# Turning only the raw pieces of W_up in the opening of an AdaLN and FFN kernel, and forming T1 to T4 from turned pieces

**Trace summary.** The page is one execution under the profiler, slowest core; times in us unless marked ns, Lnnn a source line. Parts: engine busy times, 40 slices in busy tenths (PEclk is TensorE's granted clock), DMA queues, the critical chain, the costliest instruction groups (busy, mean ns, idle before and its releaser), DMA issues.

```text
span 430.5 us, 8609 instructions
## 1 busy us (share of the span) xinstructions
PE 424.8 (99%) x2937; PEld 396.7 (92%) x2938; DVE 358.1 (83%) x648; ACT 191.5 (44%) x302; POOL 117.5 (27%) x92
## 2 busy tenths in 40 slices
PE   8999999999999999999999999999999999999997
PEld 7989999999999999999999999999999999999996
DVE  3998489697979979797997979799797989979773
ACT  4873463362625336262543636254263625426220
POOL 4971040503205050220505023050502305050230
DMA  7930140402214041230503123050312305031202
GB/s 266 350 57 3 48 151 24 151 33 90 96 41 154 24 129 41 90 105 32 163 24 124 46 78 117 24 171 24 122 49 72 123 24 171 24 122 49 80 19 97
DMA packets 18583, 38.85 MB, mean 90 GB/s; under 512 B 5095, under 2 KB 5351, under 8 KB 18571
## 3 DMA queue, kind: packets, MB, share of 16 engines
q1 hardware_dynamic: 14336, 23.86, 15.8%
q10 hardware_dynamic: 4234, 14.83, 11.4%
HBM read 21.91 MB, written 16.78 MB: 90 GB/s over the span
## 4 chain that ended last, share of the span: by engine, by line
PE 93%; ACT 3%; DMA 2%; DVE 1%; SPq 0%; issue 0%; DVEq 0%
PE bank_x L680 23%; PE bank_y L680 23%; PE bank_c L680 20%; PE y_ps L620 11%; PE bank_b L680 10%; DMA w_raw<-in_L_ffn_W_up_dram 2%; PE bank_x L686 1%; PE bank_y L686 1%; PE bank_b L686 1%; PE bank_c L686 1%; PE y_ps L628 1%; ACT w_s L493 1%; ACT w_a L493 1%; PE bank_y L717 1%; PE bank_y L663 1%; PE bank_c L695 1%
## 5 line engine op out<-in xcount | busy, mean ns | idle before, releaser
L286 POOL TENSOR_TENSOR s_sum<-a 128x512 f32<-128x512 f32 x15 | 19.5, 1301 | 283.3 <-DVE a L868 264.8
L432 ACT ACTIVATE x_hl<-x_sb 64x1024 fp32r<-64x1024 f32 x56 | 59.1, 1055 | 34.0 <-DMA out_dram<-x_sb 29.4
L863 DVE TENSOR_TENSOR x_hl<-x_sb,x_hl 64x1024 fp32r<-64x1024 f32 x56 | 68.4, 1221 | 1.7
L436 ACT ACTIVATE y_small<-y_ps 128x512 f32<-128x512 f32 x56 | 33.5, 598 | 57.7 <-PE y_ps L620 57.7
L620 PE MATMUL y_ps<-cond_hl,x_hl 128*128 x448 | 58.1, 273 | 0.0
L620 PEld LDWEIGHTS y_ps<-cond_hl,x_hl 128*128 128x128 f32 x448 | 54.7, 191 | 1.5
L680 PE MATMUL bank_x<-w_a,hl_a 128*128 128x256 f32 (+1 forms) x408 | 54.2, 288 | 0.0
L680 PEld LDWEIGHTS bank_x<-w_a,hl_a 128*128 128x128 f32 x408 | 52.9, 188 | 0.4
L868 DVE TENSOR_TENSOR a<-y_ps,y_small 128x512 f32<-128x512 f32 x56 | 38.5, 687 | 16.7 <-ACT y_small L436 16.7
L680 PE MATMUL bank_y<-w_s,hl_s 128*128 128x292 f32 (+1 forms) x384 | 51.6, 290 | 0.0
L680 PE MATMUL bank_x<-w_s,hl_s 128*128 128x292 f32 (+1 forms) x384 | 51.5, 290 | 0.0
(11 more groups left out here) (120 smaller groups left out, 566.0 us busy)
## 6 DMA issues: line engine op xcount, KB each, us to landing
out_dram<-x_sb SPq DMA_DIRECT2D x63, 256.0 KB, 2.0
x_sb<-in_x_dram ACTq DMA_DIRECT2D x28, 512.0 KB, 3.7
w_raw<-in_L_ffn_W_up_dram SPq DMA_DIRECT2D x8, 512.0 KB, 7.5
x_sb<-in_x_dram SPq DMA_DIRECT2D x4, 512.0 KB, 8.8
cond_sb<-in_L_cond_weights_dram SPq DMA_DIRECT2D x2, 256.0 KB, 10.1
out_dram<-x_sb SPq DMA_DIRECT2D x2, 128.0 KB, 1.9
router_sb<-in_L_ffn_lora_A_dram ACTq DMA_DIRECT2D x1, 128.0 KB
lora_b_sb<-in_L_ffn_lora_B_dram SPq DMA_DIRECT2D x1, 128.0 KB, 7.8
```

Of the source, the lines that this page charges most:

```text
L286: eng.tensor_tensor(s1_sum[:, :], a21[:, :], a22[:, :], ALU.add).then_inc(s1_added, 1)
L432: act.activation(x_hl[rows, t, b, :], x_sb[rows, 2 * par + t, :], ACT.Copy).then_inc(x_high, 1)
L436: act.activation(y_small[:, :].rearrange("q (g d) -> q g d", d=D), halves_of(y_ps)[:, :, 1, :], ACT.Copy).then_inc(y_small_out, 1)
L863: dve.tensor_tensor(x_hl[other, t, b, :], x_sb[rows, 2 * par + t, :], x_hl[rows, t, b, :].bitcast(fp32), ALU.subtract).then_inc(x_low, 1)
```

**Old kernel.**

| | before |
|---|---|
| time, median of 3 | 432.45 us (432.19 to 432.79) |
| span of the profiled execution | 430.5 us |
| TensorE busy | 424.8 us (99%) |
| VectorE busy | 358.1 us (83%) |
| ScalarE busy | 191.5 us (44%) |
| GpSimd busy | 117.5 us (27%) |
| DMA | 38.85 MB, mean 90 GB/s |

**Computes.**

```python
y = einsum('bct,bcd->bdt', x, cond_weights[index])       # one 64x64 matrix per sample
logits = y_flat @ gate_w.T + expert_bias
top1 = argmax(logits)                                     # one of 4 experts
base = einsum('bth,oh->bto', y, W_up)                     # W_up is 1024 x 1024
z = einsum('nh,erh->ner', y_flat, lora_A)                 # rank 8
delta = einsum('ner,ehr->neh', z, lora_B)                 # only the chosen expert's is kept
out = x + base + delta
```

**Change tried.** Only B11, B21, B12 and B22 are turned: 16 turns of weights, in another order, with other banks. ScalarE copies each turned B12 to SBUF. VectorE forms T1 and T3 from that copy and a PSUM bank, T2 = B22 - T1 and T4 = B21 - T2 from a bank and a sum in SBUF. ScalarE rounds each T from SBUF, and VectorE (7 of 16) or GpSimd (9 of 16) takes the remainder. The copies and sums lie where cond_hl and x_hl are written later. Stage semaphores for each piece replace the counters of turns. The loads of W_up come in the order 0, 4, 1, 5, 2, 6, 3, 7 in place of 6, 7, 3, 4, 2, 0, 5, 1. GpSimd takes over three remainders of operands of block 0 and the low part of lora_B; VectorE's two subtractions for lora_B go. The products of block 0 come in the order a11, a12, s1, s2, s4, s3, a22 (before: a11, s1, s2, a12, s3, s4, a22), and the y products (2,0) and (2,1) ahead of them. The period of blocks 1 to 15 is the same. Of the lists of orders, mainly the new side is shown:

```diff
+        b12_sb = early.enter_context(nc.sbuf_tensor("b12_sb", [P, OH, BANK], fp32))
+        t_sb = early.enter_context(nc.sbuf_tensor("t_sb", [P, 2, OH, BANK], fp32))
...
+        WEIGHT_OF = {"b11": "a11", "b21": "a12", "b22": "s4", 1: "s1", 2: "s2", 3: "s3", 4: "a22"}
...
+        FIRST_Y = [(0, 0), (0, 1), (1, 1), (1, 0), (2, 0), (2, 1), (3, 0), (3, 1)]
...
+        def t_slot(k, c):
+            return b12_sb[:, c, :] if k == 2 else t_sb[:, 1 if k == 3 else 0, c, :]
...
+        def low_sum(eng, k, c):
+            eng.wait_ge(t_stage[k][c], HIGH)
+            eng.tensor_tensor(turn_target(WEIGHT_OF[k], c, 1), by_k(t_slot(k, c)),
+                              turn_target(WEIGHT_OF[k], c, 0).bitcast(fp32), ALU.subtract).then_inc(t_stage[k][c], 1)
...
+            load_w_up(0)
+            load_w_up(4)
+            load_w_up(1)
+            load_w_up(5)
             sp.dma_start(lora_b_sb[:, :, :, :], lora_b.rearrange("e (p j) r -> p e j r", p=P)).then_inc(lora_b_loaded, 16)
...
             load_first_cond(0)
             sp.dma_start(x_sb[:, 0, :], x_pairs[0]).then_inc(x_loaded[0], 16)
             load_w_up(2)
...
+            load_w_up(6)
             load_first_cond(1)
             sp.dma_start(x_sb[:, 1, :], x_pairs[1]).then_inc(x_loaded[1], 16)
+            load_w_up(3)
+            load_w_up(7)
...
+            low_sum(pool, 1, 0)
+            spread_lora()
+            low_sum(pool, 2, 0)
+            low_sum(pool, 1, 1)
+            low_operand(pool, "a12", a12, 0)
+            add_s1(pool, 0)
             add_s2(pool, 0)
...
             add_s4(pool, 0)
+            low_sum(pool, 1, 2)
+            low_sum(pool, 2, 2)
+            low_sum(pool, 2, 1)
+            wait_all_turned(pool)
+            low_sum(pool, 3, 1)
+            low_operand(pool, "s4", a12, 0)
+            low_sum(pool, 4, 3)
+            low_sum(pool, 3, 3)
+            low_operand(pool, "a22", a22, 0)
...
+                for c in range(OH):
+                    act.wait_ge(t_stage[2][c], LOW)
+                    act.wait_ge(t_stage[4][c], FORMED)
...
+            round_piece("b11", 0)
+            round_piece("b21", 0)
+            copy_b12(0)
+            round_piece("b22", 0)
+            round_gate()
+            round_sum(1, 0)
+            round_piece("b11", 1)
+            round_piece("b21", 1)
+            round_lora()
+            copy_b12(1)
+            round_piece("b22", 1)
+            round_sum(2, 0)
+            move_first_y(0, 0, a11)
+            round_sum(1, 1)
+            move_first_y(0, 1, a12)
+            round_piece("b11", 2)
+            act.wait_ge(y_summed, Y_AT[0, 1])
+            round_operand("a12", a12, 0, False)
+            copy_b12(2)
+            act.wait_ge(y_summed, Y_AT[0, 0])
+            round_operand("a11", a11, 0, False)
+            round_piece("b22", 2)
+            move_first_y(1, 1, a22)
+            copy_lora(1)
+            move_first_y(1, 0, a21)
+            round_piece("b11", 3)
+            copy_b12(3)
+            round_piece("b22", 3)
+            wait_all_turned(act)
+            round_sum(4, 0)
             round_s1(0, False)
...
+            round_piece("b21", 3)
+            round_piece("b21", 2)
+            round_sum(1, 3)
+            copy_lora(0)
+            round_sum(1, 2)
+            round_sum(2, 1)
+            round_sum(2, 2)
+            round_sum(4, 1)
             round_s2(0, False)
+            round_sum(2, 3)
+            act.wait_ge(lora_stage[0], TURNED)
+            act.wait_ge(lora_stage[1], TURNED)
             round_s3(0, False)
...
+            act.wait_ge(lora_stage[0], TURNED)
+            act.wait_ge(lora_stage[1], TURNED)
+            act.wait_ge(gate_stage, TURNED)
             round_s4(0, False)
...
+            round_sum(4, 2)
+            round_sum(3, 1)
+            act.wait_ge(low["a11"], 1)
             act.wait_ge(s2_added, 1)
             act.wait_ge(s3_added, 1)
...
+            move_first_y(2, 0, a11)
+            round_gate_difference()
+            round_sum(4, 3)
+            round_sum(3, 2)
             act.wait_ge(low["s4"], 1)
...
+            move_first_y(2, 1, a12)
+            round_sum(3, 3)
+            round_sum(3, 0)
+            round_cond()
+            act.wait_ge(cond_low, 1)
+            act.wait_ge(y_summed, Y_AT[1, 1])
+            round_operand("a22", a22, 0, False)
+            move_first_z(y_ps[:, 1, 0:P])
+            act.wait_ge(y_summed, Y_AT[2, 1])
+            round_operand("a12", a12, 1, True)
             act.wait_ge(s1_added, 1)
             act.wait_ge(low["s3"], 1)
...
+            move_first_y(3, 0, a21)
+            act.wait_ge(y_summed, Y_AT[2, 0])
+            round_operand("a11", a11, 1, True)
             move_z(0, 0, 1, False)
             act.wait_ge(s1_added, 1)
             act.wait_ge(low["a22"], 1)
...
+            move_first_y(3, 1, a22)
+            act.wait_ge(y_summed, Y_AT[3, 1])
+            round_operand("a22", a22, 1, True)
...
+            def turn(b, c):
+                row, half = {"b11": (c, 0), "b21": (c, 1), "b12": (OH + c, 0), "b22": (OH + c, 1)}[b]
+                pe.wait_ge(w_up_loaded[row], 16)
+                for k in range(KH):
+                    mm = pe.transpose(bank_of((b, c))[:, k * P:(k + 1) * P],
+                                      w_raw[:, row, half * HALF + k * P:half * HALF + (k + 1) * P], ident[:, :])
+                mm.then_inc(piece_stage[b][c], 1)
...
+            def wait_piece_read(b, c):
+                pe.wait_ge(piece_stage[b][c], HIGH if b == "b12" else LOW)
+                for k in {"b11": (1,), "b21": (4,), "b22": (2, 3), "b12": ()}[b]:
+                    pe.wait_ge(t_stage[k][c], FORMED)
+            def wait_y_moved(t, h):
+                pe.wait_ge(y_summed, Y_AT[t, h])
+            def wait_pieces(b):
+                for c in range(OH):
+                    pe.wait_ge(piece_stage[b][c], LOW)
+            def wait_sums(k):
+                for c in range(OH):
+                    pe.wait_ge(t_stage[k][c], LOW)
...
+            warm_up(15, bank_y[:, 0, :])
+            turn("b11", 0)
+            turn("b21", 0)
+            warm_up(5, bank_y[:, 0, :])
+            turn("b12", 0)
+            turn("b22", 0)
+            turn_gate()
+            turn("b11", 1)
+            turn("b21", 1)
+            warm_up(3, bank_y[:, 0, :])
+            wait_piece_read("b12", 0)
+            turn("b12", 1)
+            warm_up(4, bank_y[:, 0, :])
+            pe.wait_ge(gate_stage, LOW)
+            turn("b22", 1)
             make_first_y(0, 0)
...
+            wait_piece_read("b11", 0)
             make_first_y(0, 1)
...
+            wait_piece_read("b12", 1)
+            turn("b11", 2)
+            wait_piece_read("b22", 0)
+            turn_lora(0)
+            wait_piece_read("b21", 0)
+            turn("b22", 2)
+            wait_piece_read("b11", 1)
+            turn("b12", 2)
+            wait_y_moved(0, 1)
+            turn_lora(1)
+            wait_y_moved(0, 0)
+            make_first_y(1, 1)
+            wait_piece_read("b12", 2)
             make_first_y(1, 0)
...
+            wait_piece_read("b22", 1)
+            turn("b11", 3)
+            wait_piece_read("b21", 1)
+            turn("b21", 3)
+            wait_y_moved(1, 1)
+            turn("b22", 3)
+            pe.wait_ge(lora_stage[1], HIGH)
+            turn("b12", 3)
+            wait_y_moved(1, 0)
+            turn("b21", 2)
+            wait_piece_read("b11", 2)
+            make_first_y(2, 0)
+            wait_piece_read("b12", 3)
+            make_first_y(2, 1)
+            wait_piece_read("b22", 2)
+            wait_piece_read("b11", 3)
+            wait_pieces("b11")
             multiply("a11", 0, bank_x, True)
...
+            wait_piece_read("b22", 3)
+            pe.wait_ge(lora_stage[0], HIGH)
+            wait_pieces("b21")
+            multiply("a12", 0, bank_y, True)
+            wait_piece_read("b21", 2)
+            wait_sums(1)
             multiply("s1", 0, bank_b, True)
...
+            wait_sums(2)
             pe.wait_ge(p1_out, 1)
             multiply("s2", 0, bank_x, False)
...
+            wait_piece_read("b21", 3)
+            wait_pieces("b22")
+            multiply("s4", 0, bank_c, True)
+            wait_sums(3)
             pe.wait_ge(gate_diff_low, 1)
             pe.wait_ge(u2_out, 1)
             multiply("s3", 0, bank_x, False)
...
+            wait_y_moved(2, 1)
+            turn_z(y_ps[:, 1, 0:P], 0, 0)
+            wait_y_moved(2, 0)
+            make_first_y(3, 0)
+            delta11_of(0, bank_y)
+            delta12_of(0)
+            wait_sums(4)
             last_product(0, bank_x)
...
             turn_second_z(0, bank_y)
...
+            wait_y_moved(3, 0)
             make_first_y(3, 1)
...
+            pe.wait_ge(z_ready, 2)
+            first_delta22()
+            pe.wait_ge(z_ready, 2)
+            first_delta21()
...
+            def low_piece(b, c):
+                dve.wait_ge(piece_stage[b][c], HIGH)
```

(194 more changed lines are left out.)

320 lines of the change are left out of this document (38 added, 282 removed).

**After the run.** The kernel needs nearly the same time, 0.33% less.

| | before | after |
|---|---|---|
| time, median of 11 runs each | 432.32 us | 431.21 us (430.12 to 431.98) |
| ratio of after to before | | 0.9967 (95% interval 0.9954 to 0.9979) |
| span of the profiled execution | 430.5 us | 429.2 us |
| TensorE busy | 424.8 us | 421.3 us |
| VectorE busy | 358.1 us | 362.5 us |

The kernel is faster by 0.33%, 1.4 us by the ratio of the table; between the two medians lie 1.1 us. The forecast was 3.1 us. From the start of block 1 to the end of the span both take the same: 430.5 - 52.30 = 378.2 us before, 429.2 - 51.18 = 378.0 us after. So all that the span gained or missed lies in the opening.

The account below looks back on a forecast made before the run. TensorE was taken to bound the kernel from 13 us on; 5.3 us of turns saved, about 2.2 us lost to waits for the sums, 3.1 us net, gave 429.3 us, range 427.0 to 432.0.

Parts of the forecast that it names:

- TensorE bounds the kernel, and the change can move only the start of block 1: From 13 us on TensorE is the bound; only the start of the first regular block, 52.30 us before, can move.
- 12 turns of 0.44 us, 5.3 us, leave TensorE: In the opening, 12 of 28 turns of weights go, each 0.44 us of TensorE work, 5.3 us in all.
- VectorE keeps about 44 weight operations, at 0.6 us each: In the opening: 28 remainders and 16 differences before; 12, 16 and 16 parts after, nine of them on GpSimd.
- ScalarE ends last, near 37 us: ScalarE's some 46 operations up to the last T3 piece, 0.6 us each, plus about 3 us of early waits.
- About 2.2 us are lost to waits for the sums, which leaves 3.1 of the 5.3: Of the 5.3 us saved in the opening, about 2.2 us go to waits for the sums, 3.1 us net.
- s3 starts at 38.5 to 40.5 us, and 8.7 us stand behind it: Product s3 starts then, against 38.91 before; with 8.7 us left behind it, the block starts at 47.2 to 49.2 us.
- Or the first pieces start late, GpSimd takes 1.5 us a remainder and the last sums come after 44 us: Strongest opposite case: strict order of engines for T pieces delays the sums, kernel takes 434.5 us; slower had chance 0.13.

**Why the prediction was wrong, and where it was right.**

**The main cause of the small gain: the remainders of T1 to T4 now read two SBUF tiles, and while GpSimd did its share of them, VectorE's instructions with two SBUF inputs were stretched from 0.68 to 1.78 us.** These were its own remainders of T pieces (3.3 us of stretching) and the operands' remainders and the sum for s3 (2.7 us). In all it cost VectorE 6.0 us between 25 and 38 us and made the product s3 wait until 40.73 us. With all seven of GpSimd's subtractions of that time given to VectorE, seven instructions more, every one took 0.68 us, s3 started at 38.30 us and the kernel took 428.88 us, against 431.21. That is 3.4 us less than the kernel before, at the same work: about what was forecast for the change. With VectorE's list as it was and three of GpSimd's subtractions turned into memsets, which read nothing, it took 428.37 us.

- *TensorE bounds the kernel, and the change can move only the start of block 1.* Right: from there to the end of the span it is 378.2 us before and 378.0 after.
- *12 turns of 0.44 us, 5.3 us, leave TensorE.* Right in size: its busy time fell from 424.8 to 421.3 us although the half clock put 1.55 us back, so about 5 us of work are gone.
- *VectorE keeps about 44 weight operations, at 0.6 us each.* The price was the step that failed. (The 44 are those of VectorE and GpSimd together, before and after; VectorE's own went from 31 to 35. But it lost others, and of all its instructions on 512 or more values a partition there are 50 up to block 1 before and 48 after, so its load by count was about the same.) The price was read from a stretch in which nearly each of VectorE's instructions read a turned piece from PSUM. The change moves the reads of 16 remainders from PSUM to SBUF, and there the price depends on GpSimd: a step of 0.6 us when it stands still, of 1.7 us when it works. In the trace before, one remainder of an operand took 1.56 us with GpSimd at work, and GpSimd's subtractions took up to 1.75 us in place of 1.28; those rows told of it.
- *ScalarE ends last, near 37 us.* Its last T3 piece was rounded at about 36 us, so the size was right, but it was not last: VectorE finished the remainder of s3 at 40.6 us.
- *About 2.2 us are lost to waits for the sums, which leaves 3.1 of the 5.3.* No reason was given for this size. TensorE waited 1.16 us before s1 and 2.08 before s3, 3.2 us in the profiled run, and the half clock came on top.
- *s3 starts at 38.5 to 40.5 us, and 8.7 us stand behind it.* It started at 40.73, just outside. That it came so near is luck, as the range rested on ScalarE's list and VectorE's decided; with three of GpSimd's subtractions out of the way it started at 38.85. Behind it were 10.45 us in the profiled run: 8.9 of work, close to the 8.7, and 1.55 for the half clock. In a run at full clock, with one sum of VectorE moved, it was 9.6 us: the work and, mostly, a wait of 0.44 us for VectorE's choice of z, which GpSimd had stretched to 1.30 us.
- *Or the first pieces start late, GpSimd takes 1.5 us a remainder and the last sums come after 44 us.* This did not happen. GpSimd's remainders took 1.3 to 1.75 us, but the last T piece was ready at 40 us; what GpSimd's took mattered less than what they did to VectorE's.
- *The half clock was not forecast.* A wait of 2.1 us on an engine that had been busy all along looked like 2.1 us of loss. In 4 of 11 runs there was a fall of TensorE's clock too (in the profiled one, 1.0 us into the product behind the wait), and the medians of runs with and without it are 431.68 and 430.69 us. With the wait filled by idle transposes no run of 11 had a fall; that did not make the kernel faster, though (431.27 us).
- *That the span and the time move together was taken for granted.* The median span fell by 1.7 us (430.5 to 428.8) and the median time by 1.1 (1.4 by the ratio), for the changed kernel takes 2.3 us beyond its span and the one before 1.8. With 15 unused semaphores added, the kernel before kept its 1.8 us, so it isn't their mere number; the cause is open.

In all, 1.9 us are missing from the forecast time (431.21 against 429.3): 0.5 us lie outside the span, about half a microsecond of the median goes to the fall of the clock (431.21 against 430.69 in the runs without it), and the remaining 0.9 us is the late start of block 1. The forecast's 3.1 us put it at 49.2 us; it was 50.17 in the run at full clock just named, and 51.18 with the fall. The last two parts have most likely one origin, VectorE held up by GpSimd: with GpSimd's subtractions moved the wait before s3 was 1.27 us in the profiled run, block 1 started at 47.89, and none of 4 runs had a fall.

**What to carry to other kernels.**

Before work is moved between engines, look where its inputs lie: a VectorE instruction with one input in PSUM keeps its price beside a busy GpSimd, and one with both in SBUF does not. Sharing such work with GpSimd can then be slower than giving all of it to VectorE. And when an engine loses work, follow the last sum that the next product needs; a wait taken away elsewhere (here the 1.16 us before s1) only turns into a wait further on.

**What the hardware showed that was not expected.**

- Short instructions are held as well: VectorE's choice of z on 128 x 32 values took 0.25 us in one place and 1.30 us where GpSimd had begun the remainder of a22 (with the seven subtractions on VectorE, at 40.07 us, GpSimd from 40.03 to 41.31).
- A wait of 2.1 us, on a TensorE that had been almost always busy, was followed by half the clock for 3.4 us (41.75 to 45.15), and in some runs only; with waits of 1.27 and 0.44 us in place of it, none of 4 runs had a fall.
- Two kernels that differ only in their opening differ by 0.5 us in what a launch takes beyond the span: 1.8 us before, 2.3 after, and 2.1 to 2.3 for every variant of the changed one (medians). Why is open.
